# Second projection of a graph network step: a 256-column product over both halves of W2, and an added VectorE sum

## The diff under test

W2's two f16 halves now lie side by side in one tile, `w2_pair`. For each tile of nodes and each half of the 256 hidden features, the high half of the activations multiplies both halves of W2 in one product of 256 columns, and their low half multiplies W2's high half in one product of 128 columns: two matmuls with one weight load each, where there were three. The result of a node tile is then two sums of 128 columns that lie beside each other in PSUM, in two banks per chunk instead of one. VectorE's `before_tanh` takes them in two instructions: the first scales one sum and adds b2, the second scales the other and adds the first's result, which it waits for.

```diff
-        w2_half = [sb(f"w2_half{h}", [P, 2, D], F16) for h in range(2)]
+        w2_pair = sb("w2_pair", [P, 2, 2, D], F16)
+        w2_half = [w2_pair[:, :, h, :] for h in range(2)]
...
+        t_main = sem("t_main")
         Y, LNT, INB = ps[6], ps[7], ps[5]
-        HIDB, OUTB = (ps[2], ps[3]), ps[4]
+        HIDB = (ps[2], ps[3])
+        OUTS2 = psum[:, 4:6, :].rearrange("p b (a v d) -> p (b a) v d", a=2, v=2)
...
                     for a in range(SIZES[c]):
                         for half in range(2):
-                            for i, (hw, ha) in enumerate(HALVES):
-                                last = nc.tensor.matmul(OUTB[:, a * D:(a + 1) * D], hid_half[half][ha][:, a * P:(a + 1) * P],
-                                                        w2_half[hw][:, half, :], start=(half == 0 and i == 0),
-                                                        stop=(half == 1 and i == 2))
+                            hi, lo = (v[:, a * P:(a + 1) * P] for v in hid_half[half])
+                            nc.tensor.matmul(OUTS2[:, a, :, :], hi, w2_pair[:, half, :, :], start=(half == 0), stop=(half == 1),
+                                             skip_group_check=True)
+                            last = nc.tensor.matmul(OUTS2[:, a, 0, :], lo, w2_half[0][:, half, :], start=False,
+                                                    stop=(half == 1), skip_group_check=True)
                     last.then_inc(t_out, 1)
...
-                    nc.vector.scalar_tensor_tensor(by_tile(diff[:, 0:nodes(c)], c), by_tile(OUTB[:, 0:nodes(c)], c),
-                                                   out_unscale[:, :], row_over(b2_row, c), ALU.mult, ALU.add).then_inc(t_pre, 1)
+                    d = by_tile(diff[:, 0:nodes(c)], c)
+                    nc.vector.scalar_tensor_tensor(d, OUTS2[:, 0:SIZES[c], 0, :], out_unscale[:, :], row_over(b2_row, c),
+                                                   ALU.mult, ALU.add).then_inc(t_main, 1)
+                    dve.wait_ge(t_main, turn(t, c) + 1)
+                    nc.vector.scalar_tensor_tensor(d, OUTS2[:, 0:SIZES[c], 1, :], out_unscale[:, :], d,
+                                                   ALU.mult, ALU.add).then_inc(t_pre, 1)
```

More of the change, by code:

```diff
@@ L1281, in weights_scaled @@
                 def weights_scaled():
-                    for w, half, c in ((w1_f32, [v[:, :] for v in w1_half], 0), (w2_f32, [v[:, :, :] for v in w2_half], 2)):
+                    for w, half, c in ((w1_f32, [v[:, :] for v in w1_half], 0), (w2_f32, w2_half, 2)):
                         small(nc.vector.tensor_scalar(half[0], w, mlp_scale[:, c:c + 1], None, ALU.mult))
```

## The computation

```python
agg = segment_sum(h[src], dst, num_segments=N) / deg
diff = tanh(gelu(agg @ W1 + b1) @ W2 + b2)        # W1: 128 x 256, W2: 256 x 128
h = h + (diff - decay * h) * 0.5
```

## The kernel as it stood

| | |
|---|---|
| time, median of 3 runs (range) | 1253.33 us (1253.19 to 1253.82) |
| profiled execution: time / span | 1253.04 us / 1251.3 us |
| TensorE matmul (PE) busy | 1194.6 us, 95% |
| TensorE weight load (PEld) busy | 700.4 us, 56% |
| VectorE (DVE) busy | 832.4 us, 67% |
| ScalarE (ACT) busy | 311.1 us, 25% |
| granted TensorE clock, mean | 0.976 of full speed |

### Its profile

One profiled execution on the slowest core, in us unless ns is written; L12 is line 12 of the kernel. 1 busy time (PEld: TensorE's weight loads), 2 busy tenths in 40 slices (PEclk: granted clock), 3 DMA queues, 4 the chain that ended last, 5 costly groups with the idle time before them and its releaser, 6 DMA issues.

```text
span 1251.3 us, 20169 instructions
## 1 busy us (share of the span) xinstructions
PE 1194.6 (95%) x8505; PEld 700.4 (56%) x8505; DVE 832.4 (67%) x1490; ACT 311.1 (25%) x616; POOL 67.1 (5%) x57
## 2 busy tenths in 40 slices
PE   3679997999999999999999999999999999999997
PEld 2556664665555555555555555555555555555555
DVE  8999998846556655566565655665557556566556
ACT  5567773322111111111111111111102111111112
POOL 9530003000000000000000000000000000000000
PEclk8669998999999999999999999999999999999999
DMA  4000001200000000000000000000000000000100
GB/s 136 2 2 1 2 2 69 82 16 1 1 1 1 1 1 1 1 1 1 1 1 1 2 1 1 1 1 1 1 1 1 2 1 1 1 1 1 54 24 29
DMA packets 10510, 13.89 MB, mean 11 GB/s; under 512 B 1226, under 2 KB 9074, under 8 KB 10036
## 3 DMA queue, kind: packets, MB, share of 16 engines
q1 hardware_dynamic: 7024, 10.94, 2.5%
q10 hardware_dynamic: 3396, 1.65, 0.4%
HBM read 7.70 MB, written 4.89 MB: 10 GB/s over the span
## 4 chain that ended last, share of the span: by engine, by line
PE 73%; DVE 8%; issue 1%; ACT 1%; DVEq 0%
PE psum L1013 57%; PE psum L1076 8%; PE psum L1086 7%; DVE work L1349 1%; DVE work L1343 1%; DVE work L1377 1%; DVE work L1330 1%; DVE agg L1324 1%; DVE work L1356 1%; DVE state L1379 1%; ACT work L1195 1%; DVE parts L1381 0%; DVE work L1328 0%; PE psum L1025 0%; PE psum L1042 0%
## 5 line engine op out<-in xcount | busy, mean ns | idle before, releaser
L1013 PE MATMUL psum<-adj,parts 128*128 128x512 f16 (+4 forms) x4361 | 843.4, 350 | 0.0
L1013 PEld LDWEIGHTS psum<-adj,parts 128*128 128x128 f16 x4361 | 422.5, 98 | 366.6 <-issue 0.8
L1195 ACT ACTIVATE work<-work 128x512 f32<-128x512 f32 (+2 forms) x85 | 49.2, 579 | 581.4 <-DVE work L1356 581.4
L1324 DVE TENSOR_TENSOR agg<-psum,rdeg 128x512 f32<-128x512 f32 (+3 forms) x85 | 52.5, 617 | 207.6 <-PE psum L1013 206.3
L1190 ACT ACTIVATE work<-psum,b_col,gelu_scale 128x512 f32<-128x512 f32 (+3 forms) x170 | 112.5, 712 | 233.7 <-PE psum L1076 233.7
L1086 PEld LDWEIGHTS psum<-w_half,work 128*128 128x128 f16 x1800 | 106.1, 98 | 23.9 <-issue 11.7
L1349 DVE SCALAR_TENSOR_TENSOR work<-work,mlp_scale 128x512 f16<-128x512 f32 (+3 forms) x170 | 115.1, 677 | 5.2
L1086 PE MATMUL psum<-w_half,work 128*128 128x128 f16 x1800 | 114.5, 219 | 3.4 <-DVE work L1349 2.7
L1076 PE MATMUL psum<-work,w_half 128*128 128x512 f16 (+3 forms) x510 | 109.2, 350 | 2.0 <-DVE work L1330 1.1
L1343 DVE TENSOR_SCALAR work<-work,mlp_scale 128x512 f16<-128x512 f32 (+3 forms) x170 | 75.6, 445 | 40.3 <-PE psum L1086 38.9
L533 ACT ACTIVATE adj<-psum 128x448 f16<-128x448 f32 x175 | 92.0, 544 | 34.3 <-PE psum L758 33.6
(11 more groups left out here) (181 smaller groups left out, 660.7 us busy)
## 6 DMA issues: line engine op xcount, KB each, us to landing
x_scratch<-parts SPq DMA_DIRECT2D x1, 1600.0 KB, 5.2
parts<-x_scratch SPq DMA_DIRECT2D x1, 1600.0 KB, 7.1
rdeg<-rdeg_scratch SPq DMA_DIRECT2D x1, 1568.0 KB, 7.7
x_scratch<-parts SPq DMA_DIRECT2D x4, 256.0 KB, 2.0
parts<-x_scratch SPq DMA_DIRECT2D x1, 896.0 KB, 6.0
parts<-in_x ACTq DMA_DIRECT2D x3, 256.0 KB
parts<-in_x ACTq DMA_DIRECT2D x4, 192.0 KB
out<-parts SPq DMA_DIRECT2D x3, 256.0 KB
```

Of the source, the lines that this page charges most:

```text
L1013: last = nc.tensor.matmul(bank[:, 0:n_columns], parts[:, at:at + D], adj[:, k * NP + K0[c] * P:k * NP + K0[c] * P + n_columns], start=(k = ...
L1324: nc.vector.tensor_tensor(agg[:, 0:w], bank_of(NCH + n)[:, 0:w], rdeg[:, K0[c] * P:K0[c] * P + w], ALU.mult)\
```

## Expected

TensorE was taken to bound the steps, with VectorE close behind at several hand-overs. 1253.3 + 28.7 (eleven steps) + 2 (last step) - 1.5 (fewer matmuls) = 1282.5 us; predicted 1282 us, range 1273 to 1289.

## Measured

The kernel now needs 2.2% more time.

The changed kernel takes 1281.02 us (median of 3 runs, 1280.87 to 1281.89) against 1253.33 us before: 27.7 us slower, ratio 1.0223, 95% interval 1.0209 to 1.0236.

What follows compares the result with a forecast made beforehand.

Steps and rivals of the forecast that it cites:

- the second projection's pace: Second projection: columns set the pace at 55.8 ns per 128-column matmul, weight loads are hidden, and the change keeps the columns.
- at most 1.5 us: Both products of the second projection: 600 of 1800 matmuls removed, at most about 2.5 ns each, an estimated 1.5 us gained.
- the added instruction: before_tanh: 85 added VectorE instructions, 0.75 us for four tiles, 0.61 for three; with the wait about 0.78 and 0.64.
- two added sums between chunk 0's before_tanh and chunk 2's second projection: VectorE has no slack on this stretch, so TensorE stops 0.78 + 0.64 = 1.42 us more per step.
- chunk 4's second projection: It already waits 0.43 us for the split behind another before_tanh and adds 0.64 us per step.
- chunk 5's: Chunk 5's second projection has about 0.2 us to spare and adds about 0.55 us per step.
- the other chunks: Chunks 3 and 6 have over half a microsecond of slack and add nothing.
- without a pause: From chunk 0's before_tanh to chunk 2's second projection VectorE never idles, so the added sums there cost 1.42 us per step.
- idle time of the weight loads: Claimed existing waits for VectorE: 0.44 us at chunk 2's first projection, 0.43 us at chunk 4's second.
- 28.7 us of waits in eleven steps: Waits at the second projections of chunks 2, 4 and 5: 2.6 us per step, 28.7 us in eleven steps.
- The last step and its tail: The last step, with lighter updates but an exposed tail, adds about 2 us.
- The strongest way to the other side: VectorE's idle third absorbs every added sum, only the matmuls' gain remains: 1251.8 us; chance of faster 0.03.

## Review

### Why the prediction was right, and which term was off

The main cause: the added VectorE instruction in before_tanh stands ahead of the instructions that release TensorE's projections, at places where VectorE has no slack. With that instruction alone put into the kernel before, the time rose from 1253.5 to 1283.4 us; with the new product alone and no second sum it was 1253.1 us. The change as a whole took 1281.0 us, where 1282 us (1273 to 1289) had been forecast.

- The forecast said that the second projection's pace is set by columns and not by weight loads, so that two matmuls of 256 and 128 columns save next to nothing over three of 128. The changed kernel's trace shows it: from the first matmul of a four-tile projection to the aggregation behind it are 1.32 us, where it was 1.34 us, at a granted clock of 1.00.

```profile
1046.77 0.27 PE L1089 MATMUL psum<-w_pair,work 128*128 128x256 f16 x1
...
1048.09 4.05 PE L1016 MATMUL psum<-adj,parts 128*128 128x512 f16 x18
```

  With the new product and no second sum a step is 0.11 us shorter, 1.25 us in eleven steps; the forecast's "at most 1.5 us" held. The Trainium skill, on the page "TensorE: Matmul & The Clock Gate", section "Back-to-back issue gap", puts the gap of an isolated warm matmul (one at the full clock) of N columns at N / 2.4 + 2.5 ns; as an estimate by it, eight pairs of 256 and 128 columns take 1.32 us, and the trace agrees. The same section of that page of the Trainium skill puts a stream of weight loads and matmuls of 128 columns at about 81 ns per matmul. The trace does not agree: 24 such pairs took 1.34 us before the change, 55.8 ns each.

- The forecast priced the added instruction by the one that was there, 0.75 us for four tiles with 0.03 for the wait. It measured 0.75 us and starts 0.03 us after the first one ends (1050.27 + 0.74, then 1051.04). The Trainium skill's page "VectorE: DVE Perf Modes", section "Rules for kernel authors", advises for chained VectorE operations to cut their number rather than the semaphores between them. The trace agrees: the instruction is 0.75 us, the wait 0.03.

- The forecast placed the loss: two added sums between chunk 0's before_tanh and chunk 2's second projection stop TensorE for 1.42 us; chunk 4's second projection adds 0.64 us and chunk 5's 0.55; the other chunks nothing. Measured in a step: chunk 2's second projection starts 1.32 us later, chunk 4's another 0.61, chunk 5's another 0.39. With the kernel before and the sum split in two instructions in chunks 0 and 1 only, a step grew by 1.35 us; in chunks 2, 5 and 6 only, by nothing.

- Two of its reasons were misread. It said that VectorE works on the stretch to chunk 2's second projection without a pause. The trace of the kernel before has two pauses there, of 0.69 and 0.59 us:

```profile
703.71 0.75 DVE L1377 SCALAR_TENSOR_TENSOR work<-state,decay,work 128x512 f32<-128x512 f32 x1 [0.69 <-ACT work L1195]
...
709.41 0.62 DVE L1377 SCALAR_TENSOR_TENSOR work<-state,decay,work 128x384 f32<-128x384 f32 x1 [0.59 <-ACT work L1195]
```

  They are waits for tanh on ScalarE, which itself waits for before_tanh, so they took up nothing: after the change they are 0.70 and 0.59 us. It also read idle time of the weight loads, 0.44 us at chunk 2's first projection and 0.43 at chunk 4's second, as waits of TensorE. The matmuls ahead of both ran until 0.06 and 0.07 us before the projection began, and the second of the two is put to "issue" and not to the split. Both places still had nothing to spare: VectorE's releasing instructions ended 0.06 and 0.15 us before the projections' first matmuls, the same distances as after the change, where TensorE does wait at both places (0.85 and 0.72 us).

- One term was mis-sized, and the forecast of 28.7 us of waits in eleven steps, or about 27.3 after the matmuls' gain, came to 25.1. Slack was read at the start of the weight load and not at that of the matmul, which is what is held up. Before the change:

```profile
746.86 0.62 DVE L1349 SCALAR_TENSOR_TENSOR work<-work,mlp_scale 128x384 f16<-128x384 f32 x1
...
747.99 1.17 PE L1086 MATMUL psum<-w_half,work 128*128 128x128 f16 x18
```

  Chunk 5's split ended at 747.48 us, and after the change, where the matmul waits for it, the split hands over 0.14 us after its end (1097.56 + 0.62, then 1098.32). The matmul started at 747.99, so it had 0.37 us to spare, not 0.2: 0.78 - 0.37 = 0.41 us, and 0.39 was measured. Chunk 2's second projection had 0.10 us (714.29 + 0.14 against 714.53) where none was counted: 1.42 - 0.10 = 1.32.

- The last step and its tail were put at about 2 us; they added 2.14. The setup ahead of the steps ended 0.66 us later in the profiled execution, which no step of the forecast held. Over the six profiled executions of this study that point lies between 280.55 and 281.62 us; three of them, kernels whose code up to there is the same, have 280.55, 280.99 and 281.51. So two small errors, 2.2 us too much in the steps and 0.66 us of setup left out, partly cancelled by luck.

- The strongest way to the other side, that VectorE's idle third absorbs the sums, was worth 1251.8 us. It holds in part: of 58.5 us of added VectorE time more than half cost nothing. It failed as a whole because idle time is spread over the step and the sums of chunks 0, 1, 3 and 4 stand where there is little or none.

### What to carry to other kernels

When work moves from the busiest engine to one that is 67% busy, list for each place what the second engine does next and who waits for it, and take the slack there, from the end of the releasing instruction to the start of the instruction it releases (here to the matmul, not to its weight load). A pause in which VectorE waited for TensorE took up added work (with the sum in chunk 5 such a pause went from 1.05 to 0.39 us, and the step stayed as long). The pauses that waited for what before_tanh itself releases took up none (the two for tanh stayed at about 0.7 and 0.6 us). The share of busy time did not tell these places apart: the same instruction cost nothing in three chunks and nearly its full length in two others of the same loop. And joining matmuls of 128 columns into one of 256 saved no columns here, and 600 matmuls fewer gave 0.11 us per step; count columns first, then instructions.

### What the runs showed that was not expected

With the new product and no second sum, a gain of 0.11 us per step is plain in the trace as 81.59 against 81.70 us in step after step, 1.25 us in eleven steps, and cannot be told from nothing in the whole time (1253.06 against 1253.47 us, interval 0.9988 to 1.0008). The moment at which the steps begin differs by up to 1.07 us from one profiled execution to another, so a change of this size is read from the steps and not from the whole time.
